# Attention denominators inverted by logarithm and exponential on ScalarE, with a new path for the last pair of heads

**Trace summary.** How to read it: one execution, slowest core, us unless ns; L and a number is a source line. 1 busy time by engine, 2 the same in 40 slices (tenths; PEclk the granted TensorE clock), 3 DMA queues, 4 the chain that set the end, 5 groups by cost and what they waited for, 6 DMA issues and landing times. The chain is left out here.

```text
span 203.8 us, 3340 instructions; the slowest of 8 cores (200.6 to 203.8 us)
## 1 busy us (share of the span) xinstructions
PE 185.8 (91%) x1204; PEld 122.3 (60%) x1204; DVE 151.1 (74%) x270; ACT 109.6 (54%) x197; POOL 105.7 (52%) x90
## 2 busy tenths in 40 slices
PE   7778779999999899999999999998998789988994
PEld 7555557745654547456466455485995346557974
DVE  1687859786989998979988868746866767216744
ACT  2379496796978565584444444281224737860030
POOL 7312858759667786664977574925312890003000
PEclk9999999999999999999999999999999969999999
DMA  4995062724217763782875000000000000000000
GB/s 83 243 239 129 19 149 66 198 66 96 79 41 203 171 143 117 187 175 58 189 143 105 1 3 5 0 0 3 0 3 0 0 0 0 3 0 3 0 5 13
DMA packets 10957, 14.97 MB, mean 73 GB/s; under 512 B 4187, under 2 KB 5467, under 8 KB 10908
## 3 DMA queue, kind: packets, MB, share of 16 engines
q1 hardware_dynamic: 10940, 14.75, 30.1%
HBM read 8.36 MB, written 0.07 MB: 41 GB/s over the span
## 5 line engine op out<-in xcount | busy, mean ns | idle before, releaser
L1280 ACT ACTIVATE probs<-bank 128x512 f32<-128x512 f32 x64 | 37.5, 601 | 28.4 <-PE bank L600 27.7
L977 DVE TENSOR_REDUCE mneg<-bank 128x1 fp32r<-128x512 f32 x64 | 42.1, 673 | 10.2 <-PE bank L567 9.7
L1408 POOL TENSOR_TENSOR psums<-psums,probs 128x512 f32<-128x512 f32 x32 | 45.0, 1405 | 8.9 <-ACT probs L1280 7.0
L567 PE MATMUL bank<-khaux,qaux 96*128 96x512 f32 x64 | 29.2, 463 | 5.0 <-DVE mneg L977 2.6
L607 PE MATMUL bank<-probs,vst 128*64 128x512 f32 x128 | 31.0, 605 | 0.0
L599 PE MATMUL bank<-qaux,khaux 97*128 97x512 f32 x64 | 28.6, 447 | 0.5 <-ACT probs L1280 0.5
L567 PEld LDWEIGHTS bank<-khaux,qaux 96*128 96x128 f32 x64 | 19.6, 309 | 12.6 <-DVE mneg L977 7.1
L1408 POOL TENSOR_TENSOR psums<-probs 128x512 f32<-128x512 f32 x16 | 20.4, 1276 | 12.2 <-ACT probs L1280 12.2
L661 PE MATMUL bank<-onesb 128*128 128x128 bf16 x329 | 23.5, 228 | 2.4 <-DVE onesb L886 1.1
L600 PE MATMUL bank<-qfull,klohi 128*128 128x512 f32 x64 | 25.5, 399 | 0.0
L661 PEld LDWEIGHTS bank<-onesb 128*128 128x128 bf16 x329 | 20.8, 103 | 4.6 <-DVE onesb L886 1.1
(11 more groups left out here) (204 smaller groups left out, 306.0 us busy)
## 6 DMA issues: line engine op xcount, KB each, us to landing
qfull<-qhi SPq DMA_DIRECT2D x16, 128.0 KB, 2.4
qfull<-qlo SPq DMA_DIRECT2D x16, 128.0 KB, 2.4
warena<-in_w SPq DMA_DIRECT2D x4, 512.0 KB, 3.9
w2s<-in_w SPq DMA_DIRECT2D x4, 512.0 KB, 4.7
qaux<-qhi SPq DMA_DIRECT2D x15, 128.0 KB, 2.3
cossin<-in_cos_sin SPq DMA_DIRECT2D x1, 512.0 KB, 7.2
warena<-in_rest_w SPq DMA_DIRECT2D x1, 512.0 KB, 8.9
prepw<-in_prep_w SPq DMA_DIRECT2D x1, 512.0 KB, 10.8
```

What stands on the lines that cost most here:

```text
L567: nc.tensor.matmul(MAXB[t % 2][:], qaux[0:MROW, u].rearrange("k (q t) -> k t q", t=QT)[:, t], khaux[0:MROW, g], start=True, stop=True).the ...
L977: nc.vector.tensor_reduce(mneg[:, n % 2, t:t + 1], MAXB[t % 2][:], AX.X, ALU.max, negate=True).then_inc(a_mx, 1)
L1280: nc.scalar.activation(probs[:, n % 4, t], STB[t % 2][:], ACT.Exp, scale=HD ** -0.5).then_inc(a_exp, 1)
L1408: ins = nc.gpsimd.tensor_tensor(sums, probs[:, n % 4, 0] if t == 1 else sums, probs[:, n % 4, t], ALU.add)
```

**Old kernel.**

| | before |
|---|---|
| median of 3 runs | 205.96 us (204.49 to 207.27) |
| profiled execution, its own time | 205.59 us |
| its span from first to last instruction, slowest core | 203.8 us |
| spans of the 8 cores | 200.6 to 203.8 us |
| TensorE busy | 185.8 us (91%) |
| VectorE busy | 151.1 us (74%), 270 instructions |
| ScalarE busy | 109.6 us (54%), 197 instructions |
| GpSimd busy | 105.7 us (52%), 90 instructions |

**Reference program.**

```
# x: (2, 512, 128), fp32
def attn(x, Wq, Wk, Wv, Wo):                  # 16 heads of 64, 4 groups of keys
    q, k, v = rope(x @ Wq), rope(x @ Wk), x @ Wv
    a = softmax(q @ k^T / 8 + slope[head] * (key - query))
    return (a @ v) @ Wo
x = x + attn(layernorm(x))                    # the change is in this line
x = x + cross_attn(layernorm(x), ctx, mask)   # 8 heads, 32 keys
x = x + msa(layernorm(x) * w + b)             # 16 heads of 8
x = x + moe(layernorm(x) * w + b)             # gelu of 512 hidden, one of 8 experts
```

**Modification.** The ScalarE copy of a pair's denominators becomes a logarithm (Ln), and a second ScalarE activation, Exp with scale -1, writes the reciprocals; the 28 pieces of reciprocal on VectorE go. ScalarE's table, which holds both functions, is loaded at the start and Gelu's by hand before its use. The last pair makes its denominators as rows, as the others do; logarithm, exponential and the multiplication by the output, read directly from PSUM, are done in two halves, and Wo is applied over all 128 rows of the pair at once. VectorE adds the second half to the residual after the statistics of the first. The product with Wo of pair 6 moves behind the denominators of pair 7.

```diff
@@ -136,24 +136,22 @@
...
         put(v + 2, 0, ("den", p))
         put(v + 2, 2, ("denout", p))
-        put(v + 2, 3, ("rc", p, 0))
+        put(v + 2, 3, ("rc", p))
+        put(v + 3, 0, ("norm", p))
         if v + 4 < H:
-            for c in range(1, QT):
-                put(v + 3, c - 1, ("rc", p, c))
-            put(v + 3, 3, ("norm", p))
             put(v + 4, 1, ("wo", p))
             put(v + 4, 3, ("res", p))
         else:
-            put(v + 3, 0, ("rc", p, 1), ("rc", p, 2), ("rc", p, 3), ("norm", p))
             put(v + 3, 2, ("wo", p))
             put(H, 0, ("res", p))
...
     put(H - 2, 3, ("pv", p, 0), ("pv", p, 1))
     put(H - 1, 1, ("pv", p, 2), ("pv", p, 3), ("pvout", p), ("den", p))
-    put(H - 1, 2, *[("rc", p, c) for c in range(QT)], ("norm", p))
-    put(H, 0, *[("pv", p + 1, t) for t in range(QT - 1)], ("wo", p), ("pv", p + 1, QT - 1), ("den", p + 1), ("wo", p + 1, 0), ("wo", p + 1, 1))
-    put(H, 1, ("pvout", p + 1), ("res", p), ("rc", p + 1), ("res", p + 1, 0), ("res", p + 1, 1))
+    put(H - 1, 2, ("denout", p), ("rc", p), ("norm", p))
+    put(H, 0, *[("pv", p + 1, t) for t in range(QT)], ("den", p + 1), ("wo", p), ("wo", p + 1, 0), ("wo", p + 1, 1))
+    put(H, 1, ("denout", p + 1, 0), ("rc", p + 1, 0), ("denout", p + 1, 1), ("rc", p + 1, 1),
+        ("norm", p + 1, 0), ("norm", p + 1, 1), ("res", p), ("res", p + 1, 0))
     for v in range(H + 1):
         for t in range(QT):
@@ -259,7 +257,7 @@
...
         psums = sb("psums", [P, 4, L])
         auxk, auxq = psums[:, 0], psums[0:4 * KV, 0:G]
-        rden, rlast = sb("rden", [P, L]), sb("rlast", [P, QT, 2])
+        rden = sb("rden", [P, L])
         onorm = sb("onorm", [P, 2, L])
         otsb = sb("otsb", [P, 2, L])
@@ -617,14 +615,7 @@
...
                         pe.wait_ge(a_mrow, ROWS_PE)
                         if p == PAIRS - 1:
-                            pe.wait_ge(a_rc, QT * p)
-                    if p == PAIRS - 1:
-                        for t in range(QT):
-                            for j in range(2):
-                                ins = nc.tensor.matmul(mb[:, 2 * t + j:2 * t + j + 1], psums[:, (2 * p + j) % 4, t * P:(t + 1) * P],
-                                                       ones[:, 0:1], start=True, stop=True)
-                        ins.then_inc(done, 1)
-                        return
+                            pe.wait_ge(a_dens, p)
                     for j in range(2):
                         ins = nc.tensor.matmul(mb[HD * j:HD * j + HD, :], ones[:], psums[:, (2 * p + j) % 4], start=True, stop=True)
@@ -639,17 +630,13 @@
...
                         ins.then_inc(a_misc[turn(e)[0]], 1)
                     else:
-                        pe.wait_ge(a_outs, p + 1)
-                        if e[2] == 0:
+                        f = e[2]
+                        pe.wait_ge(a_norm, p + 1 + f)
+                        if f == 0:
                             pe.wait_ge(a_mx, LAST_EXP)
-                        else:
-                            for n in range(2):
-                                pe.wait_ge(a_mfree[n], uses(n))
-                        for t in range(2 * e[2], 2 * e[2] + 2):
-                            for j in range(2):
-                                rows = slice(HD * j, HD * j + HD)
-                                ins = nc.tensor.matmul((MAXB, MISC)[e[2]][j][:, t * P:(t + 1) * P], otsb[rows, p % 2, t * P:(t + 1) * P],
-                                                       wos[rows, p], start=True, stop=True)
+                        for t in range(2 * f, 2 * f + 2):
+                            ins = nc.tensor.matmul(MAXB[f][:, t % 2 * P:(t % 2 + 1) * P], onorm[:, p % 2, t * P:(t + 1) * P], wos[:, p],
+                                                   start=True, stop=True)
                         ins.then_inc(a_last, 1)
 
@@ -701,8 +688,7 @@
...
                 elif kind == "pt":
                     if f == 0:
-                        pe.wait_ge(a_outs, PAIRS)
-                        pe.wait_ge(a_rc, QT * (PAIRS - 1) + 1)
+                        pe.wait_ge(a_norm, PAIRS + 1)
                         for signal in (x_max, x_exp, x_sum):
                             keep_warm(18, OUTB)
@@ -716,7 +702,8 @@
...
                 elif kind == "o":
                     pe.wait_ge(x_pT, f + 1)
-                    pe.wait_ge(a_lastres, 2)
+                    for n in range(2):
+                        pe.wait_ge(a_mfree[n], uses(n))
                     for t in tiles:
                         for c in range(2):
@@ -975,48 +962,31 @@
...
                     dve.wait_ge(a_sq, QT * n + t + 1)
                     nc.vector.tensor_reduce(mneg[:, n % 2, t:t + 1], MAXB[t % 2][:], AX.X, ALU.max, negate=True).then_inc(a_mx, 1)
-                elif kind == "rc":
-                    if len(e) == 2:
-                        dve.wait_ge(a_den, 2)
-                        nc.vector.reciprocal(rlast[:].rearrange("p t j -> p (t j)"), ROWB[:, 0:2 * QT]).then_inc(a_rc, 1)
-                        return
-                    p, c = e[1:]
-                    cols = slice(c * P, (c + 1) * P)
-                    if c == 0 and p >= 1:
-                        dve.wait_ge(a_norm, p)
-                    if p < PAIRS - 2:
-                        dve.wait_ge(a_dens, p + 1)
-                        nc.vector.reciprocal(rden[:, cols], dsb[:, cols]).then_inc(a_rc, 1)
-                    else:
-                        dve.wait_ge(a_den, 1)
-                        nc.vector.reciprocal(rden[:, cols], den_bank(p)[:, cols]).then_inc(a_rc, 1)
                 elif kind == "norm":
                     p = e[1]
-                    dve.wait_ge(a_rc, QT * p + QT)
+                    if len(e) == 3:
+                        cols = slice(2 * e[2] * P, (2 * e[2] + 2) * P)
+                        dve.wait_ge(a_rc, p + 1 + e[2])
+                        dve.wait_ge(a_out, p + 1)
+                        nc.vector.tensor_tensor(onorm[:, p % 2, cols], OUTB[:, cols], rden[:, cols], ALU.mult).then_inc(a_norm, 1)
+                        return
+                    dve.wait_ge(a_rc, p + 1)
                     dve.wait_ge(a_outs, p + 1)
                     nc.vector.tensor_tensor(onorm[:, p % 2], otsb[:, p % 2], rden[:], ALU.mult).then_inc(a_norm, 1)
                 elif kind == "res":
                     p = e[1]
-                    if p >= 1 and e[2:] != (1,):
+                    if p >= 1:
                         dve.wait_ge(a_mfree[turn(("wo", p - 1))[0]], frees(("wo", p - 1)))
                     if len(e) == 2:
...
                         nc.vector.tensor_tensor(res, arrived(("wo", p))[:], res, ALU.add).then_inc(a_mfree[turn(("wo", p))[0]], 1)
                     else:
-                        tiles = range(2 * e[2], 2 * e[2] + 2)
-                        if e[2] == 0:
-                            dve.wait_ge(a_rc, QT * p + 1)
-                        dve.wait_ge(a_last, e[2] + 1)
-                        for j in range(2):
-                            for n, t in enumerate(tiles):
-                                if j == 1:
-                                    dve.wait_ge(s_own, own.n - 1 + n)
-                                ins = nc.vector.scalar_tensor_tensor(out=xres[:, t], in0=(MAXB, MISC)[e[2]][j][:, t * P:(t + 1) * P],
-                                                                     scalar=rlast[:, t, j:j + 1], in1=xres[:, t], op0=ALU.mult, op1=ALU.add)
-                                if j == 0:
-                                    ins.then_inc(s_own, 1)
-                                    own.n += 1
-                        ins.then_inc(a_lastres, 1)
+                        last_residual(e[2])
+
+            def last_residual(f):
+                dve.wait_ge(a_last, f + 1)
+                res = xres[:, 2 * f:2 * f + 2].rearrange("p t d -> p (t d)")
+                nc.vector.tensor_tensor(res, MAXB[f][:, 0:2 * P], res, ALU.add).then_inc(a_lastres, 1)
 
             for e in PLAN:
@@ -1026,7 +996,9 @@
...
                 both = slice(2 * f, 2 * f + 2)
                 flat, wide = (lambda a: flat_half(a, f)), (lambda a: wide_half(a, f))
-                if kind == "stat":
+                if kind == "last":
+                    last_residual(f)
+                elif kind == "stat":
                     dve.wait_ge(a_lastres, f + 1)
                     moments(tiles, xres)
@@ -1079,7 +1051,7 @@
...
                                             ALU.mult, ALU.add).then_inc(f_xT1, 1)
 
-            for e in (("stat", 0), ("stat", 1), ("norm", 0), ("norm", 1), ("max", 0), ("rel", 0), ("max", 1),
+            for e in (("stat", 0), ("last", 1), ("stat", 1), ("norm", 0), ("norm", 1), ("max", 0), ("rel", 0), ("max", 1),
                       ("sum", 0), ("rel", 1), ("recip", 0), ("prob", 0), ("sum", 1), ("recip", 1), ("prob", 1),
                       ("res", 0), ("fstat", 0), ("res", 1), ("fstat", 1), ("fnorm", 0), ("fnorm", 1), ("fturn", 1),
@@ -1197,6 +1169,7 @@
...
```

(21 more changed lines are left out.)

**Forecast.** TensorE sets the attention's pace, with short stalls where VectorE is late, then a serial chain runs from the last denominators into the next layernorm; 205.96 - 2.3 (loop) - 0.9 (end) = 202.8 us, range 200.2 to 205.8.

**Outcome.** Run time went down by 1.3%.

| | before | after |
|---|---|---|
| median | 205.66 us (6 runs) | 202.12 us (6 runs, 201.4 to 203.75) |
| ratio | | 0.9865, 95% interval 0.9832 to 0.9899 |
| profiled execution, its own time | 205.59 us | 201.83 us |
| span of its slowest core | 203.8 us | 200.0 us |
| VectorE busy | 151.1 us | 130.5 us |

A forecast was written before the change was run, and what follows sets the result against it.

The forecast's parts named there:

- Freed VectorE time gives 2.3 us: In the loop: VectorE loses 28 reciprocals, about 26 us; half of TensorE's 4.7 us wait for maxima is real, 2.3 us gained.
- ScalarE's 5 us hide: In the loop: one more activation per pair, about 5 us in all, hides in ScalarE's 20.3 us of waiting for TensorE.
- The strongest way to end slower: In-order ScalarE delays the next head's exponentials, holding TensorE back 0.6 us per pair: about 210.2 us; slower by over 2%: 0.06.
- The end of the attention gives 0.9 us: After the loop: first half's addition ends 1.3 us earlier, second half's addition inside the statistics takes back 0.4 us: 0.9 gained.

**Why the range held the time, and where the reasons failed.**

The forecast was 202.8 us, 3.2 us less than 205.96; 202.12 us was measured, against 205.66 before, and the ratio of the two makes 2.8 us. That the sum fits is partly luck: the larger term was 0.8 us too large and had a wrong reason, the smaller was 0.45 us too small. Below, the loop is the stretch from the first to the last exponential of the attention's scores, the end is the stretch from there to the first copy of the next layernorm's transposed rows, and times are of cores at full clock.

**Freed VectorE time gives 2.3 us (wrong).** The forecast took the 4.7 us that TensorE's weight load waited for VectorE's row maxima, counted half as real and put it down to the 28 reciprocals ("most of that half", it says, yet 2.3 us is all of it). That is the step that failed. The loop gained 1.5 us, and not by the freed time: with 24 idle reciprocals of the old size put back on VectorE, so that it was busy 39.2 of 40 us, the loop stayed at 101.6 us. With the reciprocals on ScalarE but the multiplication of the output by them put back to the end of the head, the loop took 103.1 us, as before the change. Measured to TensorE's last score product it took 102.2 us instead of 102.4, so freed time gave 0.2 us at most. **So the main cause of the loop's gain is the place of that multiplication.** It used to stand right ahead of the next head's maxima, took 1.12 us at head 10 and up to 1.72 us elsewhere, and at head 10 TensorE's weight load then waited 0.38 and 0.54 us for maxima. The old reciprocals came in four pieces, the last in the third quarter of the head; ScalarE delivers them at once, so in pairs 0 to 4 the multiplication could move to the head's start, from where VectorE catches up in time. A list of VectorE's instructions would have said what stands just ahead of each late maximum; I counted the stalls and priced them with the largest block of VectorE's time.

**What the step left out.** The new place also costs something: in pair 0 the multiplication runs beside GpSimd, takes 1.78 us and delays a rotated query by about 0.8 us. With that pair's multiplication alone put back, the loop took 100.95 us instead of 101.57, and the kernel 0.982 of the time before (0.978 to 0.986) instead of 0.9865 (0.983 to 0.990); these intervals overlap, so the loop is what shows it. So the new place gains 2.2 us in pairs 1 to 4 (103.12 less 100.95) and loses 0.6 us in pair 0, and that makes the 1.5 us. My 2.3 us priced neither, and lies near the 2.2 us by chance.

The Trainium skill, page "SBUF — State Buffer", section "Who interferes with whom", says that a VectorE instruction with two SBUF inputs contends with a GpSimd instruction that reads SBUF, for a shared port pair that is an exclusive lock. The trace is in line with it: the multiplication of two SBUF tiles, which began at 58.66 us, ended at 60.44 us, 0.56 us behind the GpSimd addition that ended at 59.88 us, and in the same kernel it took 0.72 us at its shortest.

**ScalarE's 5 us hide (right).** ScalarE was busy 4.7 us longer. Without the exponentials of pairs 0 to 6 loop and end together took 112.0 us, as with them. The strongest way to end slower was that ScalarE's order would hold TensorE back by 0.6 us per pair. The loop got shorter instead. Only the last two exponentials of the scores were held back, by 0.27 us, and TensorE's work behind them did not move.

**The end of the attention gives 0.9 us (right way, too small: 1.35 us).** The forecast had three terms, all too small. The last pair's denominators were to start 1.1 us earlier, with pair 6's output product moved behind them; they started 1.62 us earlier (2.48 us behind the last exponential instead of 4.10). The path from their start to the first half's addition was to be 0.2 us shorter than the old one to the end of all additions; it was 0.76 us shorter (4.14 instead of 4.90). And the second half's addition inside the statistics was to take back 0.4 us; it took back 1.03, as TensorE's transposes wait for that addition and the warm-up products behind it. The handovers between denominators, logarithm, exponential and multiplication took 0.03 to 0.05 us each, not the 0.1 us assumed.

Runs price the parts. With pair 6's product put back in front of the denominators the end took 11.70 us instead of 10.46, so the order alone gave 1.24 us. In that order, the new form of the last pair (sums as rows, halves, scaling out of PSUM, output product over all rows) took 11.70 us where the old form took 11.58 us: it bought nothing on cores at full clock. The old form with the new order was not tried. The remaining 0.23 us (11.81 less 11.58), measured by changing the loop alone, are no gain of the end: from TensorE's last score product to the first copy both kernels took 12.47 us, and only the last exponential came later behind that product.

**What to carry to other kernels.**

When an engine's wait for another is short and rare, ask which instruction stands just ahead of the late one, not which group holds the most time: moving one instruction of 0.7 to 1.8 us per pair out of that place was worth 1.5 us here, taking the reciprocals, 22 us of VectorE's time, away from the loop was worth 0.2 us at most, except that it let that instruction move. An idle copy of the removed work, with nobody waiting for it, tells the two apart in one run. At the end of a serial chain, put first what another engine is waiting for: letting ScalarE start while TensorE does a product that nobody needs yet gave 1.24 us.

**What the hardware showed beside this.**

VectorE was 98% busy with the idle reciprocals (39.2 of 40 us) and did not set the time: the loop took 101.58 us, against 101.57 with VectorE busy 31.2 of 40 us.

Exponential and logarithm alternated with no table load between them; the changed kernel has two loads, both outside the loop, as many as the one before:

```profile
0.73 1.28 ACT L1172 ACT_TABLE_LOAD   x1 [0.73 <-PEq L1523]
```

```profile
177.07 1.28 ACT L1338 ACT_TABLE_LOAD   x1
```

The Trainium skill, page "ScalarE activation tables: per-element evaluation and per-set limits", section "What a function is on this engine", says that two functions in one set need no switch and that a load takes 1283 ns; both agree with these rows.

TensorE's granted clock fell to 0.5 (1.2 GHz) on some cores, mostly for 3.4 us at a time and at nearly fixed points of the program. The kernel before, core 1 and core 2, over the old last pair:

```profile
133.00:139.00 6.00, 6.00 (x64) 5.76 (x64) 3.52 (x16) 4.03 (x5) 0.51 (x2) 0.72 0.00 0
```

```profile
133.00:139.00 6.00, 5.62 (x71) 4.13 (x70) 4.69 (x22) 2.79 (x3) 1.51 (x2) 1.00 0.00 0
```

The drop of core 1 (mean clock 0.72) makes its end 12.44 us instead of 11.81. Ahead of it, from 127.8 to 134.7 us, TensorE was busy for all of the 6.9 us, as on core 2 over the same work, where no drop came. It came on 6 of 16 cores in the two kernels with the old last pair, and on none of 48 in the six with the new one. A drop some 8 us into the loop came on 19 of the 64 cores of the eight kernels and cost 0.8 to 0.9 us on 17 of them (1.7 and 2.5 us on the other two). One in self attention, 135 to 142 us behind the first exponential, cost 1.2 to 1.6 us. It came on 1 of 8 cores in the kernel before, on 1 in the changed kernel, on 4 with the multiplication late and on 4 without the exponentials, on 2 in each of three others, and on 7 with pair 6's product in front. That goes with the latter's poor ratio, but each count is of one execution, that execution took 207.49 us where the median of this kernel is 204.65, and why the drops come there is open.
